# Attention with routed experts on one core: split x1 scattered and loaded by DMA transposes, and x1 turned by DMA

### Which function is being tuned?

```python
# x is (8, 512, 256), float32; 16 heads of 16; 16 experts in 4 groups, 4 chosen of 2 groups; inner size 128
q, k = elu(x @ Wq + bq) + 1, elu(x @ Wk + bk) + 1
v = x @ Wv + bv
kv = einsum('bhsd,bhse->bhde', k, v)
out = sigmoid(x @ Wg + bg) * einsum('bhsd,bhde->bhse', q, kv) @ Wo + bo
x = layernorm(x + out)                                   # x1 in the kernel
weights, indices = gate(x, gate_w)                       # softmax, best 2 groups, top 4 experts
c = zeros((T, 16)).at[rows, indices].add(weights)
y = einsum('tei,eid,te->td', silu(x @ w1) * (x @ w3), w2, c)
z = silu(x @ ws1) * (x @ ws3) @ ws2                      # shared expert, inner size 256
x = layernorm(x + y + z)
```

### What was edited?

`expert_in` holds rows of 256 float16 and 256 bfloat16 values (1,024 bytes, as before). x1 is normalized into a buffer of its own, split token by token in place of the old x rows, scattered in that form, stored in float32 to DRAM and loaded back later. SyncE loads a pair with one DMA transpose of 256 x 512 two-byte values straight into the operands of the matmuls; x1 is turned with four DMA transposes per batch out of SBUF. The transposes on TensorE and the splits behind them are gone, for x1 and for the pairs. The diff, cut:

```diff
-    xs_dram = [nc.dram_tensor(f"expert_in{w}", (SLOTS, D), F32, kind="Internal").ap() for w in range(WAVES)]
+    xs_dram = [nc.dram_tensor(f"expert_in{w}", (SLOTS, 2 * D), HI, kind="Internal").ap() for w in range(WAVES)]
+    x1_dram = nc.dram_tensor("x1_rows", (NB, S, D), F32, kind="Internal").ap()
...
+        x_split = x_all[:, :, :, :].bitcast(HI)
+        x1 = sb("x1", [P, TT, D])
         x_in = sb("x_in", [P, TT, D])
-        xT_hi = sb("xT_hi", [P, KC, NB, S], HI)
-        xT_lo = sb("xT_lo", [P, KC, NB, S], LO)
+        xT = sb("xT", [P, 2 * KC, NB, S], HI)
+        xT_hi, xT_lo = xT[:, 0:KC, :, :], xT[:, KC:, :, :].bitcast(LO)
...
-        xsT_hi = [sb(f"xsT_hi{i}", [P, KC, 2 * P], HI) for i in range(3)]
-        xsT_lo = [sb(f"xsT_lo{i}", [P, KC, 2 * P], LO) for i in range(3)]
-
-        xs = [kv[:, r, 0:2 * D].rearrange("p (t d) -> p t d", t=2) for r in range(RING)]
+
         flat = "p c n -> p (c n)"
+        kv_flat = kv[:, :, :].rearrange(flat)
+        xsT = [kv_flat[:, r * 2 * D:(r + 1) * 2 * D].bitcast(HI).rearrange("p (k n) -> p k n", k=2 * KC) for r in range(RING)]
+        xsT_hi = [xt[:, 0:KC, :] for xt in xsT]
+        xsT_lo = [xt[:, KC:, :].bitcast(LO) for xt in xsT]
...
+            def store_x1(b):
+                sp.wait_ge(x1_ready, b + 1)
+                sp.dma_start(x1_dram[b].rearrange("(p t) d -> p t d", p=P), x1[:, :, :]).then_inc(x1_stored, 16)
+
+            def turn_x1(b):
+                sp.wait_ge(x1_lo_ready, b + 1)
+                sp.wait_ge(g_projected, KC * (b + 1))
+                for t in range(TT):
+                    sp.dma_start_transpose(xT[:, :, b, t * P:(t + 1) * P], x_split[:, b, t, :]).then_inc(x1_turned, 16)
+
+            def reload_x1(b):
+                sp.wait_ge(dispatched[b], 16 * TT * TOP_K)
+                sp.wait_ge(x1_stored, 16 * (b + 1))
+                sp.wait_ge(x1_turned, 16 * TT * (b + 1))
+                sp.dma_start(x_all[:, b, :, :], x1_dram[b].rearrange("(p t) d -> p t d", p=P)).then_inc(x1_back[b], 16)
...
             next_x(3)
+            store_x1(0)
+            turn_x1(0)
             next_stage(2)
             for b in range(2, 5):
                 next_stage(2 * b - 1)
                 for i in range(4 * (b - 2), 4 * (b - 1)):
                     fill_spare(i)
                 next_x(b + 2)
+                store_x1(b - 1)
+                turn_x1(b - 1)
...
             def load_xs(w, p, r, first=False):
 
                 row = sp.value_load(pair_row[0:1, NPAIR * w + p, :], min_val=0, max_val=SLOTS - PAIR)
                 if not first:
-                    sp.wait_ge(xs_transposed, NPAIR * w + p - RING + 1)
-                sp.dma_start(xs[r][:, :, :], rows_of(xs_dram[w], row)).then_inc(xs_loaded[r], 16)
+                    sp.wait_ge(h_ready, NPAIR * w + p - RING + 1)
+                sp.dma_start_transpose(xsT[r], xs_dram[w][bass.ds(row, PAIR), :]).then_inc(xs_loaded[r], 16)
...
                 fill_end(0, i)
+            store_x1(5)
+            turn_x1(5)
+            reload_x1(0)
+            store_x1(6)
+            turn_x1(6)
+            for b in range(1, EARLY):
+                reload_x1(b)
+            store_x1(NB - 1)
+            turn_x1(NB - 1)
...
-                        pool.wait_ge(x1_ready, b + 1)
+                        pool.wait_ge(x1_lo_ready, b + 1)
                     pool.indirect_dma_start(xs_dram[b // WB], bass.IndirectOffsetOnAxis(ap=slots[:, b, t, j:j + 1], axis=0),
-                                            x_all[:, b, t, :], None).then_inc(dispatched[b], 16)
+                                            x_split[:, b, t, :], None).then_inc(dispatched[b], 16)
...
             def normalize_x1(b):
                 act.wait_ge(rstd_ready, b + 1)
+                if late(b, 1):
+                    act.wait_ge(x1_lo_ready, b)
+                    act.wait_ge(x1_stored, 16 * b)
                 for t in range(TT):
-                    last = act.activation(x_all[:, b, t, :], x_all[:, b, t, :], ACT.Identity, bias=shift[:, t:t + 1],
+                    last = act.activation(x1[:, t, :], x_all[:, b, t, :], ACT.Identity, bias=shift[:, t:t + 1],
                                           scale=rstd[:, t:t + 1])
                 last.then_inc(x1_ready, 1)
+
+            def x1_hi(b):
+                act.wait_ge(x1_ready, b + 1)
+                act.activation(x_split[:, b, :, 0:D], x1[:, :, :], ACT.Copy).then_inc(x1_hi_ready, 1)
...
-            def xst_hi(g, r):
-                act.wait_ge(xs_transposed, g + 1)
-                if late(g, RING):
-                    act.wait_ge(h_ready, g - 3)
-                act.activation(xsT_hi[r][:, :, :], t_bank[r % 2][:, :].rearrange("p (c n) -> p c n", c=KC),
-                               ACT.Copy).then_inc(xst_hi_ready, 1)
...
-                act.activation(aT_hi[r % 2][:, :], a_pair, ACT.Copy).then_inc(at_hi_ready, 1)
-
-            def group(q, last=False):
+                act.activation(aT_hi[r % 2].rearrange("p (t n) -> p t n", t=2), a_by_line, ACT.Copy).then_inc(at_hi_ready, 1)
...
+            def x1_lo(b):
+                dve.wait_ge(x1_hi_ready, b + 1)
+                dve.tensor_tensor(x_split[:, b, :, D:].bitcast(LO), x1[:, :, :], x_split[:, b, :, 0:D],
+                                  ALU.subtract).then_inc(x1_lo_ready, 1)
...
-                dve.wait_ge(dispatched[n], 16 * TT * TOP_K)
+                dve.wait_ge(x1_back[n], 16)
...
-            def xst_lo(g, r):
-                dve.wait_ge(xst_hi_ready, g + 1)
-                dve.tensor_tensor(xsT_lo[r][:, :, :], t_bank[r % 2][:, :].rearrange("p (c n) -> p c n", c=KC),
-                                  xsT_hi[r][:, :, :], ALU.subtract).then_inc(xst_lo_ready, 1)
...
-                    pe.wait_ge(x1_ready, b)
-                    transpose_x(x_all[:, b - 1, :, :], x1_transposed)
...
-                    pe.wait_ge(x1t_lo_ready, KC * b)
+                    pe.wait_ge(x1_turned, 16 * TT * b)
...
-            def transpose_xs(g, r, use):
-
-
-                pe.wait_ge(xs_loaded[r], 16 * use)
-                for c in range(KC):
-                    for i in range(2):
-                        last = pe.transpose(t_bank[r % 2][:, c * 2 * P + i * P:c * 2 * P + (i + 1) * P],
-                                            xs[r][:, i, c * P:(c + 1) * P], ident[:, :])
-                last.then_inc(xs_transposed, 1)
...
+            def up_pair(g, r, chunk, use):
+
+
+                pe.wait_ge(xs_loaded[r], 16 * use)
...
-                    pe.wait_ge(xst_lo_ready, g + 1)
-                    if not (last and i >= 2 * RING - 2):
-                        transpose_xs(g + 2, (r + 2) % RING, q + 1 + (i + 2) // RING)
-                    up_pair(g, r, chunks[i])
+                    up_pair(g, r, chunks[i], q + 1 + i // RING)
```

More of the change, by code:

```diff
@@ L93, in attention_and_experts @@
         wa_flat = wa_stage[:, :, :].rearrange("p c n -> p (c n)")
-        zeros = wa_flat[:, 0:FILL_ROWS * D // P]
-        end_zeros = wa_flat[:, 0:PAIR * D // P].rearrange("p (t d) -> p t d", d=D)
+        zeros = wa_flat[:, 0:FILL_ROWS * D // P].bitcast(HI)
+        end_zeros = wa_flat[:, 0:PAIR * D // P].bitcast(HI).rearrange("p (t d) -> p t d", d=2 * D)
         ident = sb("ident", [P, P])
@@ L187, in attention_and_experts @@
         aT_lo = [wa_lo[:, 1, i * PAIR:(i + 1) * PAIR] for i in range(2)]
-        xsT_hi.append(wa_hi[:, 1, 2 * PAIR:].rearrange("p (c n) -> p c n", c=KC))
-        xsT_lo.append(wa_lo[:, 1, 2 * PAIR:].rearrange("p (c n) -> p c n", c=KC))
         s_act = x_in[:, :, :].rearrange(flat)[:, 0:S]
@@ L193, in attention_and_experts @@
         a_pair = bias_heads[:, :, :].rearrange(flat)
+        a_by_line = a_pair.rearrange("p (n t) -> p t n", t=2)
         h_banks = [[bank("h1_even"), bank("h3_even")], [bank("h1_odd"), bank("h3_odd")]]
@@ L228, in attention_and_experts @@
         bn_ready, mv_ready, rstd_ready = sem("bn_ready"), sem("mv_ready"), sem("rstd_ready")
-        x1_ready, x1_transposed, rstd_step = sem("x1_ready"), sem("x1_transposed"), sem("rstd_step")
-        x1t_hi_ready, x1t_lo_ready = sem("x1t_hi_ready"), sem("x1t_lo_ready")
+        x1_ready, x1_turned, rstd_step = sem("x1_ready"), sem("x1_turned"), sem("rstd_step")
         logits_ready, gating_step, r_exp_ready = sem("logits_ready"), sem("gating_step"), sem("r_exp_ready")
@@ L235, in attention_and_experts @@
         experts_ready, c_of_slot_ready, weight_step = sem("experts_ready"), sem("c_of_slot_ready"), sem("weight_step")
-        xs_transposed, xst_hi_ready, xst_lo_ready = sem("xs_transposed"), sem("xst_hi_ready"), sem("xst_lo_ready")
+        x1_hi_ready, x1_lo_ready, x1_stored = sem("x1_hi_ready"), sem("x1_lo_ready"), sem("x1_stored")
+        x1_back = [sem(f"x1_back{b}") for b in range(NB)]
         h_ready, pair_silu_ready, pair_a_ready = sem("h_ready"), sem("pair_silu_ready"), sem("pair_a_ready")
@@ L323, in _ @@
                 fill_spare(i)
+            store_x1(4)
+            turn_x1(4)
```

(83 more changed lines are left out.)

### What did one profiled run look like?

One profiled execution on the slowest core, in us unless ns is written; L12 is line 12 of the kernel. 1 busy time (PEld: TensorE's weight loads), 2 busy tenths in 40 slices (PEclk: granted clock), 3 DMA queues, 4 the chain that ended last, 5 costly groups with the idle time before them and its releaser, 6 DMA issues.

```text
span 640.9 us, 13485 instructions
## 1 busy us (share of the span) xinstructions
PE 497.9 (78%) x3554; PEld 354.0 (55%) x3555; DVE 430.9 (67%) x1200; ACT 304.3 (47%) x659; POOL 290.7 (45%) x334
## 2 busy tenths in 40 slices
PE   1799898979988969899998878888988899771200
PEld 1355555435554636787886666777877785431200
DVE  2456877767765686778786444577878785685754
ACT  3526646555353443466665555656766665121000
POOL 1001106674574730266565400365446462777773
PEclk9999998998989889899999999999999999997655
DMA  7021174674751230488789867688888863334342
GB/s 204 33 83 57 43 246 161 225 250 147 309 210 71 99 106 2 118 292 284 242 287 305 296 235 247 189 284 270 249 279 270 283 220 133 106 117 127 93 131 99
DMA packets 64091, 118.63 MB, mean 185 GB/s; under 512 B 9760, under 2 KB 23088, under 8 KB 64048
## 3 DMA queue, kind: packets, MB, share of 16 engines
q1 hardware_dynamic: 51216, 84.55, 40.0%
q0 software_dynamic: 12288, 33.57, 16.6%
q10 hardware_dynamic: 544, 0.00, 0.0%
HBM read 55.17 MB, written 62.91 MB: 184 GB/s over the span
## 4 chain that ended last, share of the span: by engine, by line
PE 41%; DVE 14%; issue 12%; POOL 11%; SPq 8%; DMA 8%; ACT 5%; DVEq 0%; ACTq 0%; POOLq 0%
POOL wa_stage L452 4%; PE t L1340 4%; PE h_even L1149 4%; PE h_even L1151 4%; PE h_even L1150 4%; PE h_odd L1149 4%; DMA kv<-expert_in 3%; PE h_odd L1150 3%; PE h_odd L1151 3%; POOL q_fm L452 2%; SPq L327 2%; PE t L1156 2%; PE y L1186 2%; POOL gate L452 2%; PE h_even L1195 2%
## 5 line engine op out<-in xcount | busy, mean ns | idle before, releaser
L440 POOL DMA_INDIRECT expert_in<-x_all,slots x128 | 132.6, 1036 | 93.8 <-PE h_odd L1151 38.7
L1044 DVE TENSOR_TENSOR wa_lo<-bias_heads,wa_hi 128x256 bf16<-128x256 f32 x96 | 40.8, 425 | 57.7 <-ACT wa_hi L642 56.1
L452 POOL DMA_INDIRECT wa_stage<-expert_out,result_of x64 | 62.5, 976 | 25.3 <-issue 17.8
L1340 PE MATMUL t<-ident,kv 128*128 128x128 f32 x384 | 58.8, 276 | 13.1 <-DMA kv<-expert_in 10.3
L426 POOL TENSOR_SCALAR neg_mean<-mv 128x4 f32<-128x4 f32 x16 | 4.6, 290 | 134.2 <-DVE mv L699 134.1
L452 POOL DMA_INDIRECT q_fm<-expert_out,result_of x32 | 31.9, 995 | 73.0 <-DMA expert_out<-q_exp 57.3
L1025 DVE TENSOR_TENSOR xsT_lo<-t,xsT_hi 128x512 bf16<-128x512 f32 x72 | 49.4, 688 | 8.6 <-ACT xsT_hi L617 6.0
L1340 PEld LDWEIGHTS t<-ident,kv 128*128 128x128 f32 x384 | 44.2, 142 | 19.5 <-issue 7.3
L1151 PE MATMUL h_even<-xsT_hi,we_lo 128*128 128x256 f16 x192 | 52.8, 275 | 0.0
L1150 PE MATMUL h_even<-xsT_lo,we_hi 128*128 128x256 bf16 x192 | 52.7, 275 | 0.0
L1149 PE MATMUL h_even<-xsT_hi,we_hi 128*128 128x256 f16 x192 | 52.6, 274 | 0.0
(11 more groups left out here) (222 smaller groups left out, 1491.9 us busy)
## 6 DMA issues: line engine op xcount, KB each, us to landing
kv<-expert_in SPq DMA_DIRECT2D x96, 256.0 KB, 3.1
expert_out<-k_exp SPq DMA_DIRECT2D x48, 256.0 KB
expert_out<-q_exp SPq DMA_DIRECT2D x48, 256.0 KB, 3.2
expert_in<-wa_stage SPq DMA_DIRECT2D x16, 512.0 KB
expert_in<-wa_stage SPq DMA_DIRECT2D x32, 256.0 KB
stage<-in_L_ffn_w SPq DMA_DIRECT2D x48, 128.0 KB
x_in<-in_L_attn_x SPq DMA_DIRECT2D x8, 512.0 KB, 4.5
out<-gated SPq DMA_DIRECT2D x8, 512.0 KB, 3.1
```

The lines of the kernel that those rows point to most:

```text
L440: pool.indirect_dma_start(xs_dram[b // WB], bass.IndirectOffsetOnAxis(ap=slots[:, b, t, j:j + 1], axis=0), x_all[:, b, t, :], None).then_i ...
L452: pool.indirect_dma_start(y_got[i][:, j, :], None, ys_dram[w], bass.IndirectOffsetOnAxis(ap=result_of[:, b, t, j:j + 1], axis=0)).then_inc ...
L1044: dve.tensor_tensor(aT_lo[r % 2][:, :], a_pair, aT_hi[r % 2][:, :], ALU.subtract).then_inc(at_lo_ready, 1)
L1340: last = pe.transpose(t_bank[r % 2][:, c * 2 * P + i * P:c * 2 * P + (i + 1) * P], xs[r][:, i, c * P:(c + 1) * P], ident[:, :])
```

### How long did it take before?

| what | value |
|---|---|
| time, median of 3 runs | 640.95 us (639.27 to 647.2) |
| profiled execution's own time | 642.7 us, span 640.9 us |
| busy: PE, DVE, ACT, POOL | 78%, 67%, 47%, 45% of the span |
| DMA queue of SyncE, queue of GpSimd | 84.55 MB and 33.57 MB, 40.0% and 16.6% of 16 engines |
| chain that ended last | PE 41%, DVE 14%, issue 12%, POOL 11%, SPq 8%, DMA 8%, ACT 5% |

### Faster or slower?

Run time went up by 17.4%.

The kernel after takes 756.47 us (median of 10 runs, 752.60 to 760.56) against 644.96 us before (median of 10 runs): 1.1741 times as long, 95% interval 1.1697 to 1.1786. The profiled execution after has a span of 754.7 us, that of before 640.9 us: 113.8 us between them. Slow executions enter no ratio; further down these are one of four of the kernel with its stores on ScalarE (1,593 us, the other three 735.3 to 743.0) and two of seven of the kernel before beside the last two kernels (648 and 686 us).

A forecast was written before the change was run, and what follows sets the result against it. The prediction held TensorE and the DMA engines both nearly full in the pair stage, and TensorE the chain in the attention batches. It summed 641 + 19 (pairs) + 28 (batches) = 688 us, range 625 to 830.

The forecast's parts named there:

- a net 4 us to each of seven, 28 us: Attention batches: TensorE saves 1.7 us but waits for the turned x1, a net loss of 4 us per batch, 28 us.
- a landing of 2.9 us from a plain load: Attention batches: the turned x1 lands 2.9 us after issue, as a plain load shows.
- SyncE's order and the zero fills: Attention batches: the turn stands in SyncE's order behind zero fills, eight of which take 12.22 us to issue.
- The 1.7 us saved: Attention batches: TensorE saves 1.7 us but waits for the turn.
- 19 us more: Pair stage: DMA-bound at 2.9 us per pair, so 96 pairs lose 19 us rather than win.
- short transposed pieces to be twice as dear: Pair loads: turning makes a load at least twice as dear as the plain 0.66 us of all engines.
- 37 loads by 100 us, 2.70 us a pair: Pair stage before the change: a pair takes 100/37 = 2.70 us, with TensorE and DMA engines both nearly full.
- 1.3: Pair stage: us of all DMA engines for one transposed load, within 1.54 + 1.3 = 2.9 us per pair.
- 27 to 59 us: Pair stage: gain if only the removed float32 transposes, ScalarE copy and VectorE subtraction counted.
- the way to 610 us: Pairs and routing: transposes at plain-load rate and enough slack win 0.35 us per pair, 34 us; faster had chance 0.17.

The follow-up runs named there:

- the last two kernels: The kernel after with pairs loaded by a plain DMA, 722.70 us, and the same in 1,024 pieces of 256 bytes, 723.94 us.

### Why the direction was right and the size was wrong

**Main cause, the batches.** The prediction said that TensorE would wait for the turned x1 in each attention batch, and gave a net 4 us to each of seven, 28 us. The place was right; the size was not. The batches take 77.4 us more, 11 us each: TensorE is idle in them for 64.7 us more, 49.3 of it waiting for the turned x1, and busy for 12.7 us more at a lower clock. With x1 transposed on TensorE again and all else left, the kernel took 681.7 us in place of 756.5, and the batches came back by 66 us. With all DMA transposes left but TensorE not waiting for the latest (the logits were computed from the x1 of the batch before), it took 695.5 us, 61 us less, and the batches came back by 52 us. So the main cause of the slowdown is TensorE standing still, in program order, for x1 to come back through the DMA queue.

**Where the 4 us were mis-sized.** The prediction took a landing of 2.9 us from a plain load and named SyncE's order and the zero fills without a price. Three terms were missing, and a fourth had been taken off for nothing.
- The issue. The four transposes of a batch are issued one after another, each 1.28 us in the median and up to 3.28 us beside other transfers; in a batch where they stood behind four zero fills the four took 9.16 us.
- The order. In that batch the split x1 was ready at 172.0 us and SyncE came to it at 176.1, behind the fills, a load and a store. With the turn put ahead of them in five batches, and the rest unchanged, the kernel took 726.3 us, 30 us less, of which 27 in the batches.
- The clock. TensorE stood for up to 11 us in a batch and then ran its next matmuls at about half speed (mean granted clock 0.70 in one stand of 10.9 us and 0.65 in the 5.4 us behind it): a matmul of `attend` has a median of 1,061 ns after and 592 ns before, the mean granted clock of the batches fell from 0.95 to 0.83, and TensorE was busy 12.7 us longer with 56 matmuls fewer. That is a term of the waiting, and most of it went with it: in the kernel with x1 on TensorE the median is 593 ns again and the mean granted clock 0.92. The two levels are 1.2 and 2.4 GHz. The Trainium skill says the same in TensorE: Matmul & The Clock Gate, "Part 1: The HAM clock gate": an idle array is put at 1.2 GHz. The trace agrees, with that 0.65 right behind the stand and 1.00 in the 8 us after.
- The 1.7 us saved. The prediction took the transposes of x1 off TensorE's time. TensorE had done them, 1.71 us a batch, where it would otherwise have waited for ScalarE's `q_exp`. Without them, and with the new split of x1 ahead of `q_exp` on ScalarE, it waits 35.9 us for `q_exp` in the seven batches, where it had waited 16.4 us for x1. No run took this wait away by itself.

**The pairs: sum nearly right, mechanism half wrong.** The prediction gave them 19 us more, since it held the DMA engines to be the bound and short transposed pieces to be twice as dear. They take 28.9 us more. (It divided 37 loads by 100 us, 2.70 us a pair. The lines that it read cover 110 us, 2.97 us a pair; redone with that, its sum for the pairs gives about 18 us in place of 19, so the slip changed little.) The time of the engines that it put in for a transposed load was near: with the stores issued by ScalarE, the queue of the transposed loads held the 16 engines for 56.2% of 70 us over 27 loads and two fills, at most 1.46 us a load, where the prediction had 1.3. The bound was another, and the pieces were not what was dear. A plain load of the same 256 KB in 1,024 pieces of 256 bytes gave 723.9 us, and one in packets of 2 KB gave 722.7: the length of the pieces makes no difference to the time. A DMA share near 1 was no ceiling either: with those stores on ScalarE the share rose from 0.98 to 1.10, the kernel fell to 740.3 us and the pairs by 19 us. The term that the prediction left out is SyncE's own time: 1.255 us to issue a transposed load against 0.354 us for a plain one, with 0.58 us for a store and 0.68 us for the lookup of the row behind it, 2.55 us a pair where nothing else comes between. From the first store to the last SyncE waited 87.0 us for other engines before and 16.4 us after. In the 16 pairs in which it also issues a zero fill a pair takes 4.15 us in place of 3.41, which is 11.2 of the 28.9 us. What is left between the kernel with its stores on ScalarE and those with plain loads (740.3 against 723 us) was not divided between the issue and the transposes' way through the engines; it stays open.

**What the removed work was worth.** The prediction set 27 to 59 us for the transposes, copies and subtractions taken off the pairs, if nothing else came. It was far less. With plain loads the pairs had none of that work and no dear load, and took 263.7 us against 268.3 before. TensorE was busy 32 us less in them and idle 27 us more (58.4 us in place of 31.4). So as this kernel is built the change had about 5 us to win there, not 27 to 59, and the way to 610 us (607 by its own terms) that the prediction named as the strongest on the other side was not open. How much of the idle time is due to the reloads of x1 that also came into this stage, and how much to TensorE's own sequencer, no run divided.

**Transposing DMAs against plain ones.** The Trainium skill states in Advanced Engine Details and Errata, "X-Bar Transpose (TRN2)", that transpose DMAs are as fast as regular ones, and it expects 350 to 400 GB/s for a core. This case differs, and the measurement decides: the issue of 256 KB takes 1.255 us against 0.354 us for a plain load, so that one queue can move 209 GB/s of transposes at most, and with plain loads the kernel was 34 us shorter.

The terms add up: 0.6 us ahead of the batches, 77.4 in them, 6.5 between them and the pairs, 28.9 in the pairs and 0.4 at the end are the 113.8 us between the two traces.

### What carries over to other kernels?

Before work is moved from an engine to a DMA, price the issue and the place in the issuing queue, and then ask which engine waits for the landing in program order; a round trip that left TensorE waiting 3 to 11 us a batch cost more than the 1.7 us of transposes it replaced, and the clock afterwards costs again. Time taken off an engine counts only if no wait moves into its place: look at what stands directly behind the removed work, as about 12 us of transposes of x1 and 59 us of transposes of the pairs were taken off TensorE here and waits came for most of it. Where a transposing DMA is kept, issue it ahead of bulk fills, and give the queue that carries it as little else as can be.

### What did the runs show of the hardware?

- A DMA transpose holds SyncE's queue for about 1.25 us, for 256 KB out of DRAM (median 1,255 ns, 96 times) as for 128 KB out of SBUF (median 1,280 ns, 32 times); beside other transfers up to 3.8 us. A plain load of 256 KB took 354 ns, and 404 ns in eight times as many pieces.
- The DMA share of the profile passed 1 (1.10 in 70 us with transfers on three queues); a share of 0.98 did not mean that nothing more would go through.
- 1,024 pieces of 256 bytes cost this kernel no more than 128 packets of 2 KB (723.9 and 722.7 us), though they are eight times as many; SyncE's queue then held the 16 engines for 69.4% of 70 us in place of 64.2%.
